# Gated graph layers: dense products one superblock ahead, superblock sums in four groups, gates that wait for the needed superblock

**Profiler page.** The page is one execution under the profiler, slowest core; times in us unless marked ns, Lnnn a source line. Parts: engine busy times, 40 slices in busy tenths (PEclk is TensorE's granted clock), DMA queues, the critical chain, the costliest instruction groups (busy, mean ns, idle before and its releaser), DMA issues.

```text
span 5205.4 us, 76481 instructions
## 1 busy us (share of the span) xinstructions
PE 3652.9 (70%) x24940; PEld 2906.8 (56%) x24941; DVE 2731.7 (52%) x7740; ACT 2655.3 (51%) x3881; POOL 3183.8 (61%) x3230
## 2 busy tenths in 40 slices
PE   5276777776777677774687777777847777777766
PEld 3144444444555466674666656666646666565655
DVE  7244444444444455663555655555635556555554
ACT  4055555555555455663555555555634555454553
POOL 4666666666666666625666666666466666666664
PEclk8578787788777788886888888887978888887887
DMA  7377676666666776775666666666756666566664
GB/s 249 81 188 191 184 192 190 189 190 190 186 190 190 213 243 205 228 230 163 224 208 220 215 210 209 216 208 217 246 166 198 209 202 219 193 211 196 197 202 129
DMA packets 782770, 1039.48 MB, mean 200 GB/s; under 512 B 91561, under 2 KB 656937, under 8 KB 782377
## 3 DMA queue, kind: packets, MB, share of 16 engines
q1 hardware_dynamic: 515064, 645.79, 37.7%
q0 software_dynamic: 152064, 311.63, 22.4%
q10 hardware_dynamic: 115248, 77.10, 4.7%
HBM read 783.68 MB, written 250.48 MB: 199 GB/s over the span
## 4 chain that ended last, share of the span: by engine, by line
PE 48%; issue 16%; another core or an unknown queue 14%; DVE 13%; ACT 4%; DVEq 2%; DMA 1%; POOL 1%; ACTq 0%; SPq 0%; POOLq 0%
PE psum L841 22%; PE psum L823 14%; PE psum L796 4%; DVE message_halves L1257 4%; PE psum L808 4%; DVE message_halves L1255 3%; ACT wide_counts L666 2%; DVEq L1110 2%; DVE aggT L1158 2%; ACT messages_region L689 1%; DVE messages_region L1219 1%; PE psum L766 1%; PE psum L768 1%; PE psum L767 1%
## 5 line engine op out<-in xcount | busy, mean ns | idle before, releaser
L549 POOL DMA_INDIRECT ring_region<-messages,edge_src x3168 | 3129.7, 988 | 1918.9 <-issue 1153.4
L666 ACT CAST wide_counts<-messages_region 128x864 fp32r<-128x864 f16 (+1 forms) x1596 | 1553.2, 1031 | 958.4 <-remote 552.5
L841 PE MATMUL psum<-wide_counts,message_halves 128*128 128x432 f32 x7448 | 1779.2, 392 | 166.9 <-issue 149.6
L841 PEld LDWEIGHTS psum<-wide_counts,message_halves 128*128 128x128 f32 x7448 | 1514.8, 207 | 362.7 <-issue 260.9
L823 PE MATMUL psum<-messages_region 128*128 128x238 bf16 (+2 forms) x5376 | 907.0, 328 | 384.5 <-issue 273.9
L689 ACT CAST messages_region<-psum 128x504 f16<-128x504 f32 x1344 | 737.7, 584 | 581.9 <-PE psum L823 253.1
L823 PEld LDWEIGHTS psum<-messages_region 128*128 128x128 bf16 x5376 | 594.0, 120 | 698.7 <-issue 529.2
L1255 DVE CAST message_halves<-messages_region 128x256 fp32r<-128x256 f32 (+1 forms) x1596 | 616.1, 386 | 655.4 <-remote 433.6
L808 PE MATMUL psum<-onehot,ring_region 128*128 128x36 bf16 x9504 | 396.8, 180 | 551.9 <-issue 470.9
L1257 DVE TENSOR_TENSOR message_halves<-messages_region,message_halves 128x256 fp32r<-128x256 f32 (+1 forms) x1596 | 751.2, 471 | 54.9
L1144 DVE TENSOR_TENSOR aggT<-aggT,psum 128x36 f32 x792 | 152.5, 193 | 1112.5 <-remote 977.0
(11 more groups left out here) (103 smaller groups left out, 1595.1 us busy)
## 6 DMA issues: line engine op xcount, KB each, us to landing
messages_region<-counts SPq DMA_DIRECT2D x532, 768.0 KB
counts<-messages_region SPq DMA_DIRECT2D x1344, 128.0 KB
ring_region<-messages,edge_src POOLq DMA_INDIRECT x3168
messages<-pieces_out ACTq DMA_DIRECT2D x98, 192.0 KB
messages_region<-plain SPq DMA_DIRECT2D x21, 896.0 KB
temps<-states ACTq DMA_DIRECT2D x98, 128.0 KB
states<-temps ACTq DMA_DIRECT2D x98, 128.0 KB
plain<-temps ACTq DMA_DIRECT2D x98, 128.0 KB
```

What stands on the lines that cost most here:

```text
L549: nc.gpsimd.indirect_dma_start(out=rows[:, n % RING, h * QC + c, :], out_offset=None, in_=messages[layer], in_offset=bass.IndirectOffsetOn ...
L666: nc.scalar.copy(wide_counts[:, v % UBUF, :, cols], stage[v % ABUF][:, :, cols]).then_inc(s_wide, 1)
L841: mm = nc.tensor.matmul(psum[:, 6 + kg % 2, 0:DQ * W], halves[:, v % UBUF, b % HB, half * P:(half + 1) * P], wide_counts[:, v % UBUF, :, c ...
```

**Old kernel.**

- time, median of 3: 5210.59 us
- the profiled execution's own time: 5207.15 us
- its span: 5205.4 us
- TensorE busy: 3652.9 us (70%)
- VectorE busy: 2731.7 us (52%)
- ScalarE busy: 2655.3 us (51%)
- GpSimd busy: 3183.8 us (61%)
- mean granted clock of TensorE: 0.81
- first dense product: 1797.0 us
- first gather of layer 1, of layer 2: 2361.88 us, 3784.86 us

**Computes.**

```python
h = jnp.maximum(_layernorm(x, axis=-1), 0.0)
h = h @ lin_w.T + lin_b
for i in range(3):
    m = h @ weight[i]
    agg = jax.ops.segment_sum(m[src], dst, num_segments=12500)
    h = gru_cell(agg, h, w_ih, w_hh, b_ih, b_hh)   # r, z, n gates
return x + h
```

**Change tried.** Layers 1 and 2 get 98 blocks (one superblock) ahead: 70 at the end of the layer before, and 28 (`HEAD`) at a place "-1" ahead of the layer's step 0. The rest is spread evenly over 109 steps, three fewer than the layer has, where it was 14 blocks a step from block 84 on. The twelve additions of a superblock are done three a step in four steps in layers 1 and 2, after the step's splits. The plan of tiles follows: a superblock counts as added three steps after its last dense step, where it was the step `begun + 6 - 5`. The gate products wait for the sums of the superblock that their tile needs, where they waited for all that were added in earlier steps.

```diff
-LEAD = 5
+HEAD = 28
+LEAD = 98
+FINISH = 3
+ADD_GROUPS = 4
...
+    def own_blocks(layer, s, lead):
+        first = NB * DENSE0[layer]
+        count = NB * len(DENSE_OF[layer])
+        if s < DENSE_FROM[layer]:
+            return first + lead
+        steps = STEPS[layer] - DENSE_FROM[layer] - (FINISH if lead else 0)
+        return first + lead + min(-(-(count - lead) * (s + 1 - DENSE_FROM[layer]) // steps), count - lead)
+
+    def needed_quads(layer, t):
+        last = min(NQ, int(bound(t)) + 1) - 1
+        return DQ * max(DENSE0[layer] + last // SQ - DENSE_OF[layer][0] + 1, DENSE0[layer])
...
-        dense = begun + GSB - 1 - (LEAD if layer else 0)
+        lead, spread = (LEAD, ADD_GROUPS - 1) if layer else (0, 0)
+        blocks = NB * (DENSE0[layer] + i + 1)
+        dense = next(s for s in range(-1, STEPS[layer]) if own_blocks(layer, s, lead) >= blocks) + spread
         return max(begun - 1 if offset < DQ else begun + (offset - DQ) // 2, dense)
...
+            lead = LEAD if ahead and layer else 0
+            end = NB * (DENSE0[layer] + len(DENSE_OF[layer]))
+            if lead:
+                at[layer, -1] = range(d, d + HEAD)
+                d += HEAD
...
+                now = own_blocks(layer, s, lead)
+                if ahead and layer < LAYERS - 1 and now == end and s >= STEPS[layer] - FINISH:
+                    parts = 0
+                    while parts < PARTS - 2 and s >= step_of[2 * HB * P * (parts + 2) // TN - 1] + TAIL_SPARE:
+                        parts += 1
+                    now = min(max(d, end) + STEP_BLOCKS, max(d, end + parts * 2 * HB))
+                    now = min(now, end + LEAD - HEAD)
+                at[layer, s] = range(d, max(d, now))
+                d = max(d, now)
...
-                    summed[d // NB] = where
+                    groups = ADD_GROUPS if ahead and where[0] else 1
+                    for g in range(groups):
+                        summed.setdefault((where[0], where[1] + g), []).append(
+                            (d // NB, range(g * DQ // groups, (g + 1) * DQ // groups)))
...
-                if dense_done(summed, layer, s):
-                    pe.wait_ge(s_dadd, dense_done(summed, layer, s))
+                quads = dense_done(summed, layer, s) if general else needed_quads(layer, t)
+                if quads:
+                    pe.wait_ge(s_dadd, quads)
...
-                    ended = [kg for kg, where in summed.items() if where == (layer, s)]
                     for w in units.get((layer, s), ()):
-                        while ended and UN * SLICES * (ended[0] + 1) <= w - UBUF * UN:
-                            add_superblock(layer, ended.pop(0), s)
                         split(w)
-                    for kg in ended:
-                        add_superblock(layer, kg, s)
+                    for kg, quads in summed.get((layer, s), ()):
+                        add_superblock(layer, kg, quads, s)
```

More of the change, by code:

```diff
@@ L149, in dense_blocks @@
         at, d = {}, 0
-        ends = [NB * (DENSE0[layer] + len(DENSE_OF[layer])) for layer in range(LAYERS)]
         for layer in range(LAYERS):
-            for s in all_steps(layer, TILES_AT[layer]):
[L153 to L167, removed]
+            lead = LEAD if ahead and layer else 0
[3 more added lines that the diff above has]
+                d += HEAD
+                assert d == NB * DENSE0[layer] + lead
+            step_of = {t: step for step, t in TILES_AT[layer].items()}
+            for s in all_steps(layer, TILES_AT[layer]):
+                now = own_blocks(layer, s, lead)
[7 more added lines that the diff above has]
+                d = max(d, now)
+        assert d == NB * (DENSE0[-1] + NSB)
         return at
@@ L188, in gated_graph_layers @@
     AHEAD, BEHIND = dense_blocks(True), dense_blocks(False)
[L189 to L193, removed]
     def added(layer, s):
@@ L198, in dense_done @@
     def dense_done(summed, layer, s):
-        return DQ * sum(1 for where in summed.values() if where < (layer, s))
+        return sum(len(quads) for where, adds in summed.items() for _, quads in adds if where < (layer, s))
+    for layer in range(LAYERS):
+        for s, t in TILES_AT[layer].items():
+            assert needed_quads(layer, t) <= dense_done(units_and_sums(AHEAD, True)[1], layer, s)
     with ExitStack() as ctx:
@@ L698, in layer_steps @@
             def layer_steps(layer, tiles_at, units):
+                for w in units.get((layer, -1), ()):
+                    widen(w)
                 for s in all_steps(layer, tiles_at):
@@ L881, in layer_steps @@
                 _, summed = units_and_sums(blocks_at, wide is None)
+                for d in blocks_at.get((layer, -1), ()):
+                    dense_block(d)
                 for s in all_steps(layer, tiles_at):
@@ L1144, in add_step, with add_superblock @@
                     nc.vector.tensor_tensor(cols, cols, window(n, h), ALU.add).then_inc(s_add, 1)
-            def add_superblock(layer, kg, s):
+            def add_superblock(layer, kg, quads, s):
                 k = DENSE_OF[0][kg] if kg < KD else (kg - KD) % NSB
-                dve.wait_ge(s_dense, UN * SLICES * (kg + 1))
+                if quads[0] == 0:
+                    dve.wait_ge(s_dense, UN * SLICES * (kg + 1))
+                if layer:
+                    dve.wait_ge(s_zero, NT * layer)
                 dve.wait_ge(s_add, added(layer, s + 1))
[L1150 to L1155, removed]
+                for part in (quads[:len(quads) // 2], quads[len(quads) // 2:]) if len(quads) > 6 else (quads,):
+                    values = lows_of(SQ * k + part[0], len(part))
+                    for low, q in zip(values, part):
+                        cols = aggT[:, bass.ds(low, W)]
                         if kg or q:
@@ L1260, in layer_steps @@
                 units, summed = units_and_sums(blocks_at, wide is None)
+                for w in units.get((layer, -1), ()):
+                    split(w)
+                for kg, quads in summed.get((layer, -1), ()):
+                    add_superblock(layer, kg, quads, -1)
                 for s in all_steps(layer, tiles_at):
```

**Outcome.** Run time stayed within half a per cent, up by 0.39%.

The kernel became slightly slower: 5227.3 us (5211.83 to 5239.48) against 5206.33 us (5188.4 to 5245.44), medians of 22 runs each, a ratio of 1.0039 with a 95% interval of 1.0026 to 1.0052. The profiled execution after took 5223.97 us with a span of 5221.9 us, 16.5 us more than the span before.

What follows compares the result with a forecast made beforehand. It took GpSimd's gathers and TensorE to hold each other back, with 411 us of ring-slot waits bounding the win between layer boundaries. 5210.6 - 105 - 11 + 40 gave about 5135 us, 8 times in 10 between 5060 and 5205.

Steps and rivals of the forecast that it cites:

- The waits for ring slots, 411 us, bound what a smoother TensorE can win; two thirds of the gates' 160.8 us come back, -105 us.: Between layer boundaries: GpSimd's 411 us waiting for slots TensorE has not freed bounds the win; about two thirds of the wait: -105 us.
- The change lets the gates wait only for what they need.: Gate products, waiting 160.8 us in 26 waits behind all superblock sums, would wait only for superblocks their tile needs; within -105 us.
- 14 fewer blocks before the last tile at each boundary, -11 us.: At two layer boundaries, 14 fewer blocks (28 products, 5.5 us) run before the last message tile GpSimd awaits: -11 us.
- Three more tail steps, twice, +40 us.: Layers 1 and 2: tiles 45 to 48 move to steps 112 to 115, at 8.5 to 8.8 us a step: +40 us.
- The 28 blocks ahead of step 0 cost about 0.: 28 blocks put ahead of step 0 fill a stretch where TensorE waits for rows anyway: about 0.
- The way to the other side that the prediction named: Ring already absorbs gate waits, spread additions shift VectorE's delays into every step, longer tails stay: about 5240 us; slower given 0.14.

Runs made afterwards that it cites:

- run 84: Not a run's label: "run" is a verb here, in "did not run 84 blocks ahead", of dense blocks at a layer's end in the kernel before.

**Why the prediction was wrong.**

The main cause of the outcome is where the last four tiles of layers 1 and 2 ended up. The change counts the last superblock as added only at step 111, so these tiles run at steps 112 to 115 instead of 107 to 112, behind the last gathered rows, where nothing hides them. Making that one move alone in the kernel before cost 16.0 us (ratio 1.0037, 1.0016 to 1.0058), against 1.0039 (1.0026 to 1.0052) for the whole change. Taking the late tiles out of the change again, by ending the dense products three steps earlier, brought it to 0.999 (0.9968 to 1.0011) of before; that edit also took the second, smaller part of the longer tails away, 28 dense blocks behind the last gathered rows of layer 1.

**"The waits for ring slots, 411 us, bound what a smoother TensorE can win; two thirds of the gates' 160.8 us come back, -105 us."** This step failed, and it carried the forecast. It took it that GpSimd's waits for ring slots shrink when TensorE has less to wait for. Inside a layer a step is 12.3 us, of which eight gathers take 10.0 us and a pause about 2.3 us. By the trace this pause is indeed the wait for a ring slot (the last section has the counts), but it does not follow TensorE's load. With half of the dense products left out, TensorE's busy time in an 800 us stretch fell from 604 to 477 us and the kernel became only 86 us of 5290 faster, 0.1 to 0.3 us a step, while the waits for ring slots stayed (442.6 us against 411.3 us). With one gather of eight left out and TensorE's work whole, it became 467 us faster, 1.19 us for each of 392 gathers. GpSimd's stream of gathers sets the pace, with a wait in it that less work on TensorE did not shorten, and TensorE has room under it. The Trainium skill's page "Trainium Kernel Development and Optimization", section Performance Expectations, says that busy time of matmuls is a poor measure of how near TensorE is to its limit, and that the busy share of weight loads is a better one. This trace agrees: matmuls were busy 70% of the span, weight loads 56%, both before and after, and TensorE had room for 10% more products in the run with seven gathers.

**"The change lets the gates wait only for what they need."** This failed too: the new condition asks for nothing less. At each of the 147 tiles it waits for the same number of additions as the old one, since the first tile that is due after a superblock's sums already needs them. Alone it was worth nothing (ratio 1.0008, 0.9986 to 1.0031), and the gates' wait between 2500 and 3700 us was 59.4 us, where the kernel before had 58.2 us. The whole change did shorten the wait, from 160.8 to 84.9 us over the span, by adding in four steps and the places of tiles that follow from that. The idle time in front of the dense products rose from 166.9 to 376.3 us, and GpSimd issued 520 gathers in 800 us instead of 521.

**"14 fewer blocks before the last tile at each boundary, -11 us."** Wrong at both. The kernel before did not run 84 blocks ahead at a layer's end, as the text ahead of the prediction has it: by its plan it ran 70, as the kernel after does. In layer 0 the kernel after runs 14 of them one step earlier, directly behind the last sums:

```profile
2303.64 5.95 PE L863 MATMUL psum<-wide_counts,message_halves 128*128 128x432 f32 x28 [0.48 <-issue]
```

There they come before the last tiles still, and the time from the last sums to layer 1's first gather did not fall (68.3 us before, 71.3 us after). In layer 1 the kernel before had only the last step's own 14 blocks behind its last sums. The change put 28 more there, since the layer's own blocks end two steps later. With late tiles alone this tail was 40.1 us, with the whole change 51.4 us (on another chip), so about 11 us for them. With the 28 blocks there and the last tile at step 112, it was 34.8 us, where the kernel before had 22.8 us, so 12.0 us for them.

**"Three more tail steps, twice, +40 us."** The mechanism was right and is the main cause. The tails grew by 28.9 and 16.9 us, 45.8 us together. I took 8.5 to 8.8 us for a tile step from steps that held dense products or waited for gathered rows; bare ones at the end of the kernel took 4.1 to 5.3 us, and the 28 dense blocks made up about 11 us in layer 1. What the sum lacked is the other side: tiles that leave a layer seem to make it shorter. With the late tiles alone the tails grew by 31.9 us and the layers shrank by 11.3 us, and the kernel took 16.0 us more.

**"The 28 blocks ahead of step 0 cost about 0."** Not tested alone. The first gather of layer 1 to that of its ninth step took 92.8 us before and 92.0 us after, so nothing shows.

**The balance.** In the two traces the tails are 45.8 us longer, the part before layer 1 is 6.2 us longer, and layers 1 and 2 are 35.7 us shorter. These are single traces, and the medians say less: the change is 21.0 us slower, so all that is not tail became 24.8 us shorter, and about 11 us of that is tile work that moved into the tails. That leaves about 14 us. The run with the dense products ending six steps early gives the same: it took 10.1 us less than the kernel before on its chip, with tails 3.7 us longer. Its interval is 17 us less to 6 us more, so a gain inside the layers is likely but not shown clear of noise, and it is far from 105 us. Its trace has layers 19.2 us shorter than a trace of the kernel before on the same chip, but that trace was 11.2 us above its median. Spreading the additions seems to be what helps there: with the additions in one group again the two layers took 42.2 us more than in that run, and the kernel stood at 1.0067 of before (1.0043 to 1.0092). The two kernels differ in the end of the dense products as well, so the size is not that of the spreading alone.

The way to the other side that the prediction named, that the ring already absorbs the gates' waits while the longer tails stay, 5240 us, is what happened, at 5227.3 us. It was given too little weight. Counting gathers would have said so in part: eight at 1.25 us are 10.0 us of a 12.3 us step, which left 2.3 us a step at the most, and that was there to read before. So was the plan, by which the new condition asks for the same counts as the old.

**What to carry to other kernels.**

A wait that is removed is worth only what the slowest stream gains: count that stream's instructions in a fixed stretch before and after, and test the reading by leaving out part of each engine's work, since one gather fewer and half of the products fewer told the two apart at once. Work that was moved later inside a layer cost nothing that these runs could show, but work pushed past the layer's last gathered rows lengthened every layer's end; list what runs behind the last input in the old and in the new order. A plan that says when a result counts as ready moves its users too, so read the new places of the last few before looking at the average. And before a narrower wait is priced, work out for each user whether it waits for a smaller count at all.

**What the runs showed of the hardware.**

GpSimd spends 0.95 us (the median) on one gather of 128 rows and pauses 0.30 us before the next, in all runs here. The Trainium skill's page "DMA: Bandwidth & Descriptors", section Latency and other measured facts, puts the first byte of a transfer issued by GpSimd at about 1 us and lays it to the work of GpSimd's own cores. The 0.95 us here are the length of the instruction, and the first byte comes later: in the kernel before the first packet of layer 1's first gather starts 4.45 us after the gather's start (2366.33 and 2361.88 us), and those of the second step's gathers start 1.66 us after theirs (median).

I had not expected the pause between two steps. In the first steps of a layer, with the ring empty, it is 0.30 us like any other; these are the eighth to tenth gathers of layer 1 in the kernel after, across the border of its first two steps:

```profile
2377.07 0.95 POOL L568 DMA_INDIRECT ring_region<-messages,edge_src  x1 [0.30 <-issue]
2378.32 1.03 POOL L568 DMA_INDIRECT ring_region<-messages,edge_src  x1 [0.30 <-issue]
2379.65 0.95 POOL L568 DMA_INDIRECT ring_region<-messages,edge_src  x1 [0.30 <-issue]
```

Later it has a median of 2.4 us in both kernels, as here between two steps of layer 0:

```profile
1388.33 0.95 POOL L568 DMA_INDIRECT ring_region<-messages,edge_src  x1 [0.30 <-issue]
1391.85 0.94 POOL L568 DMA_INDIRECT ring_region<-messages,edge_src  x1 [2.57 <-remote]
```

It stayed with half of the dense products (mean 2.1 us in layer 1) and with seven gathers a step (2.4 us), so it follows neither the dense products nor the gathers in number. The profile mostly calls its end "remote", but the times of the semaphore updates in the trace tell more. In layers 1 and 2 of the kernel before, from the fifth step of each on, 158 of 216 steps begin with a pause of over 1 us. In 152 of these the first gather starts 0.78 or 1.63 us after the update that says that TensorE has summed the rows of four steps earlier. So the pause is the wait for a slot of the ring. Yet in 107 of the 158 the recorded end of those sums lies before the end of the previous step's gathers: the update came 3.6 us after the recorded end (median), and with half of the dense products 7.2 us after it. VectorE sees the sums no sooner: of its 86 first additions of a step that had waited over 1 us, 71 start within 0.2 us of the update. Recorded ends of TensorE's products are modelled, so a part of the lag may be in the record. What holds the update back stays open. The pause costs about 2.0 us a step beyond the 0.30 us, in 396 steps more than all that this change touched.

With half of the dense products TensorE's mean granted clock fell to 0.737 from the 0.805 to 0.812 of the four runs with all of them and all gathers on the same two chips, and with seven gathers a step, where it was busier, it rose to 0.835.
